# One-hot rows of the layers formed on GpSimd, behind the gathers, in place of VectorE

## The chip, the cores and the metric

The kernel runs on one core of a Trainium2 chip. The metric is the time of one execution on the device in microseconds (us). The kernel before took 15385.09 us, the median of 3 runs (15372.33 to 15392.76).

## What is computed

A graph of 12,500 nodes with 32 channels and 400,000 edges, sorted by destination. First comes one equivariant message pass (L0), then three spline-convolution layers (L1), each followed by a batch norm. Reduced to what matters here, for one of the three layers:

```python
basis, wi = _basis(edge_attr)                 # 8 corners of a 4x4x4 grid of taps
z = einsum('nc,kco->nko', x, W)
msg = sum over s of basis[:, s, None] * z[src, wi[:, s]]
agg = segment_sum(msg, dst) / max(count, 1)   # one sum per destination node
x = _bn(leaky(agg + x @ R + b) + x)           # the third layer has no leaky
```

Every edge needs its source's row `x[src]` (a gather), and every edge's message must be added to its destination's node (the segment sum).

## The kernel before, in words

Edges are cut into 3125 tiles of 128, one edge per partition. A step works on 32 tiles, so each phase has 98 steps: one phase of L0 and three layers of L1, 392 steps in all. The kernel can run a wide or a narrow program, chosen by the data; these inputs take the narrow one.

The segment sum is done by TensorE. A tile's destinations lie in a window of J = 16 nodes (slots), so each edge has a slot number of 0 to 15, and a one-hot row of 16 says which slot it is. In a layer VectorE multiplies one-hot rows with the outer product of the spline weights (`bm`, L1237) and the weights with the gathered rows (`xm`, L1254), four tiles (a chunk `ch`) at a time, eight chunks in a step; TensorE multiplies the two (L1547), ScalarE copies the product to SBUF (L792), and TensorE applies the taps of the step before (L1570). A scan on VectorE (L961 to L970) joins windows that span tiles.

The source rows come by gathers on GpSimd (POOL, L571): one indirect DMA per tile, into `xg`, which has two buffers (`par`), each of four quarters of eight tiles. A quarter of the buffer is free when VectorE has made `xm` of the same quarter two steps before (`xm_ready`). In a layer two tiles of a step (the last one of quarter 1 and of quarter 3) are not gathered but picked by TensorE (`pick_products`, L1559) and VectorE (L1197, L1246, L1250), so that a layer's step has 30 gathers, and a step of L0 has 32.

The slot number is kept in two parts in `meta` (channels 3 and 4, a quarter and a place). At the start of each step VectorE joins them (`slot`, L1204 in a layer, L1038 in L0) and compares them with 0 to 15 for all 32 tiles at once (`onehot`, L1215 in a layer, L1045 in L0). SP loads `idx` and `meta` ahead of the steps (L410 to L426). All engines' orders are written out by hand; waits are semaphores.

Of the kernel before, what the change touches and what calls it, by code (L numbers as in the profile page):

```python
# [27 lines left out]
P = 128  # L28
# [39 lines left out]
def graph_kernel(nc, nodes, edges, a, out):  # L68
# [8 lines left out]
    META = 9  # L77
# [18 lines left out]
    with ctx:  # L96
# [39 lines left out]
        window4 = sb("window4", [P, NB])  # L136
# [4 lines left out]
        w4_col = sb("w4_col", [P, 1])  # L141
# [23 lines left out]
        slot = sb("slot", [P, STEP])  # L165
        onehot = sb("onehot", [P, STEP, CH])
# [14 lines left out]
        xt = sb("xt", [P, 2, BANK])  # L181
# [6 lines left out]
        BIG = max(TABLES_AT + 3 * NI, 3 * TILES, 2 * S_F + XM_F + 16 * P, 2 * WB * ROW0 + 3 * NODE_F, (ATTR + 9 + 2 * META) * P)  # L188
# [6 lines left out]
        quarter_t = big[:, TABLES_AT + NI:TABLES_AT + 2 * NI]  # L195
        place_t = big[:, TABLES_AT + 2 * NI:TABLES_AT + 3 * NI]
        dst_i = place_t.bitcast(I32)
        counted = quarter_t
# [9 lines left out]
        slot_i = big[:, (at + 1) * P:(at + 3) * P].bitcast(I32)  # L208

        table_f = big[:, (at + 3) * P:(at + 8) * P]  # L210
        src_t = big[:, (at + 8) * P:(at + 9) * P].bitcast(I32)
        meta_flat = big[:, (at + 9) * P:(at + 9 + META) * P]
# [23 lines left out]
        picked, at = part(at, (J, CH))  # L236
        assert at <= BIG

# [116 lines left out]
        def sync_program(sp, path):  # L355
            STEPS = path.steps
            if path.narrow:
# [3 lines left out]
                sp.dma_start(meta[:, 0, 5:META, :], a["sh_t"][:, 0:1, :, :].rearrange("p n c i -> p (n c) i")  # L361
# [9 lines left out]
            else:  # L371
# [18 lines left out]
                def store_block(b):  # L390
                    sp.wait_ge(rad_in, 16 * (b + 1))
                    sp.dma_start(rad_items[ds(b * P, P), :], attr_r[:, 7 * P:15 * P]).then_inc(rad_stored, 16)
                    sp.wait_ge(item_out, 4 * (b + 1))
# [12 lines left out]
            sh_table = a["sh_t"] if path.narrow else meta_items[:, :, 5:META, :]  # L406
# [11 lines left out]
            def load_meta(i, par, used, table, first, end):  # L418
# [4 lines left out]
                sp.dma_start(meta[:, par, 3:5, :], meta_items[:, ds(i, 1), 3:5, :].rearrange("p n c i -> p (n c) i")  # L423
# [20 lines left out]
            def store_tables():  # L444
# [3 lines left out]
                with nc.allow_non_contiguous_dma(reason="the channels of an iteration lie together"):  # L448
                    sp.dma_start(by_step[:, :, 3, :], quarter_t.rearrange("p (n i) -> p n i", i=STEP)
                                 ).then_inc(meta_stored, 16)  # L450
                    sp.dma_start(by_step[:, :, 4, :], place_t.rearrange("p (n i) -> p n i", i=STEP)
# [3 lines left out]
                sp.wait_ge(meta_stored, 32)  # L455
# [12 lines left out]
            def load_slots():  # L468

                sp.sem_inc(loads_go, 1)  # L470
                sp.dma_start(meta[:, 0, 3:5, :], meta_items[:, 0:1, 3:5, :].rearrange("p n c i -> p (n c) i")
                             ).then_inc(meta_loaded[0], 16)
# [5 lines left out]
            else:  # L478
# [4 lines left out]
                load_meta(0, 0, 0, sh_table, 5, META)  # L483

            def l0_loads(i, par, twice, more=True):
# [4 lines left out]
                load_meta(i, par, 0 if early and i < 2 else i - 1, sh_table, 5, META)  # L490
# [37 lines left out]
            def layer_loads(l, i, par, twice):  # L528
# [3 lines left out]
                load_meta(i, par, (l + 1) * STEPS if early else (l + 1) * STEPS + i - 1, coord_table, 0, 3)  # L532
# [35 lines left out]
        def pool_program(pool, path):  # L568
# [26 lines left out]
            def gather_sources(table, phase, par, twice, group_free, rest=STEP, picked_in=()):  # L595
                pool.wait_ge(idx_loaded[par], 16 * phase * steps_of(path, par) + 8 * twice)
                pool.sem_inc(gathers_go, 1)
                for q in range(4):
# [3 lines left out]
                    for r in range(QUART):  # L602
                        s = QUART * q + r
                        if s >= rest or q in picked_in and r == PICK:
                            continue
                        gather(xg[:, par, s, :], table, idx[:, par, s:s + 1]).then_inc(x_in[par][q], 16)
# [34 lines left out]
            for l in range(LAYERS):  # L641
                pool.wait_ge(x_stored, 16 * WB * (l + 1))

                def layer_gathers(i, par, twice):
# [4 lines left out]
                    gather_sources(x_rows, l + 1, par, twice, free, padded if last else STEP, path.picks)  # L649
# [22 lines left out]
        def scalar_program(act, path):  # L672
# [3 lines left out]
            def copy_block(b):  # L676
                act.wait_ge(item_tr, b + 1)
                if due(b):
# [6 lines left out]
                nc.scalar.copy(meta_t[:, :, 8, :], ps[:, 2, 0:P].rearrange("p (n i) -> p n i", n=4)  # L685
                               ).then_inc(item_out, 1)
                nc.scalar.copy(src_t, ps[:, 2, P:2 * P]).then_inc(item_out, 1)
# [149 lines left out]
        def vector_program(dve, path, steps_before):  # L837
# [10 lines left out]
            def narrow_tables():  # L848
# [4 lines left out]
                link(v.tensor_scalar(first_dst, first_dst, HALF.bit_length() - 1, (HALF // GROUP).bit_length() - 1,  # L853
                                     ALU.arith_shift_right, ALU.arith_shift_left))
                link(v.tensor_scalar(quarter_t.bitcast(I32), dst_i, NG.bit_length() - 1, None, ALU.arith_shift_right))
                link(v.tensor_tensor(quarter_t, quarter_t.bitcast(I32), first_dst, ALU.subtract))
                link(v.tensor_scalar(place_t.bitcast(I32), dst_i, NG - 1, None, ALU.bitwise_and))
                link(v.tensor_copy(place_t, place_t.bitcast(I32)))
# [23 lines left out]
            else:  # L882
# [23 lines left out]
                link(v.tensor_scalar(window4[:, used], tile_of[:, used], float(TILES), float(1 << 20), ALU.is_ge,  # L906
# [3 lines left out]
                v.scalar_tensor_tensor(window4[:, used], tile_of[:, used], float(NG), window4[:, used], ALU.mult,  # L910
# [7 lines left out]
                LINKS = 4  # L918

                def table_block(b):  # L920

                    if due(b):
                        dve.wait_ge(attr_in, 16 * b)
                        dve.wait_ge(rad_in, 16 * b)
                        dve.wait_ge(rows_ready, 3 * b)
                    v.tensor_copy(w4_col[:], window4[:, ds(b, 1)]).then_inc(dve_step, 1)
# [8 lines left out]
                    v.tensor_scalar(slot_i[:, 0:P], dst_r, NG.bit_length() - 1, None, ALU.arith_shift_right  # L935
                                    ).then_inc(dve_step, 1)
                    v.tensor_scalar(slot_i[:, P:2 * P], dst_r, NG - 1, None, ALU.bitwise_and).then_inc(dve_step, 1)
                    v.tensor_copy(table_f[:, 0:3 * P], attr_r[:, 0:3 * P]).then_inc(rows_ready, 1)
                    dve.wait_ge(dve_step, base + b * LINKS + 4)
                    v.tensor_scalar(table_f[:, 3 * P:4 * P], slot_i[:, 0:P], w4_col[:, 0:1], None, ALU.subtract  # L940
                                    ).then_inc(rows_ready, 1)
                    v.tensor_copy(table_f[:, 4 * P:5 * P], slot_i[:, P:2 * P]).then_inc(rows_ready, 1)
# [37 lines left out]
            MASKS = 1  # L980
# [20 lines left out]
            def l0_step(i, par, twice, prior, with_scan, with_count=False):  # L1001
# [4 lines left out]
                def features(g):  # L1006
# [5 lines left out]
                    sh0 = meta[:, par, 5, its]  # L1012
                    sh1 = meta[:, par, 6:9, its].rearrange("p i n -> p n i")
# [18 lines left out]
                for q4 in range(4):  # L1032
                    at = at + G0
                    features(q4)
                    if q4 == 0:
                        if due(i):
                            sum_inputs(i - 1, 7)
                        v.scalar_tensor_tensor(slot[:], meta[:, par, 3, :], float(GROUP), meta[:, par, 4, :], ALU.mult, ALU.add  # L1038
                                               ).then_inc(dve_step, 1)
                        at = at + MASKS  # L1040
                        dve.wait_ge(dve_step, at)

                        if due(i):
                            dve.wait_ge(deg_done, i)
                        v.tensor_tensor(onehot[:, :, 0:J], slot[:].unsqueeze(2).to_broadcast([P, STEP, J]),  # L1045
# [25 lines left out]
            l0_step(1, 1, 2, base0 + MASKS + 4 * G0, True)  # L1071
            per0 = MASKS + 4 * G0 + SCAN
# [114 lines left out]
            LINKS1 = 8  # L1187

            def l1_step(l, i, par, twice, prior, with_scan):
# [14 lines left out]
                v.scalar_tensor_tensor(slot[:], meta[:, par, 3, :], float(GROUP), meta[:, par, 4, :], ALU.mult, ALU.add  # L1204
# [517 lines left out]
```

## Time and profile before

| | us |
|---|---|
| median of the 3 timed runs | 15385.09 |
| the three runs | 15372.33 to 15392.76 |
| span of the profiled execution | 20957.9 |
| PE, DVE, ACT, POOL busy in that span | 15299.0, 11387.0, 3304.1, 11380.3 |

No time of its own is given for the profiled execution beside its span, and the span is a third longer than any timed run. Durations below come from the profiled execution; the metric is the timed median. Lines as L571 are those of the kernel before.

### The profile page before, as it was taken

The page shows a single profiled execution, that of the slowest core. Times are in us where ns is not written, and L with a number is a line of the kernel's source. Part 1 is how long each engine was busy: PE and PEld are TensorE (multiplying, and loading weights), DVE is VectorE, ACT ScalarE, POOL GpSimd, SP SyncE. Part 2 cuts the span into 40 slices and gives each one's busy share as a digit, 9 for nine tenths or more (in the row PEclk, how much of TensorE's full clock was granted, in tenths as well). Part 3 has the DMA queues.
Part 4 walks back from the last instruction along what each step waited for, and adds up shares of the span by engine and source line. Part 5 has one row for each costly group of instructions (what it writes and reads, how often), then busy time and mean ns, then how long its engine had stood idle before and what let it go on. Part 6 is the DMA issues. An engine that isn't in the chain of part 4 may idle for free.

```text
span 20957.9 us, 179979 instructions
## 1 busy us (share of the span) xinstructions
PE 15299.0 (73%) x55111; PEld 8212.8 (39%) x55111; DVE 11387.0 (54%) x19145; ACT 3304.1 (16%) x4009; POOL 11380.3 (54%) x12003
## 2 busy tenths in 40 slices
PE   7788888888866767676666676667666676766676
PEld 3333333333333444443433343444443343434343
DVE  4556666656655555555545555555555555555555
ACT  1111111111111111111111111111111111111111
POOL 5445555555545555555545555555554555555554
PEclk7666666666678888888878888888887888888888
DMA  1000000000010000000010000000001000000000
GB/s 33 13 14 15 15 15 15 15 14 15 15 24 16 16 16 16 16 16 16 16 23 16 17 16 16 16 16 16 17 16 23 16 16 16 16 16 16 16 16 22
DMA packets 886190, 353.06 MB, mean 17 GB/s; under 512 B 604191, under 2 KB 877680, under 8 KB 885872
## 3 DMA queue, kind: packets, MB, share of 16 engines
q0 software_dynamic: 386208, 210.78, 5.9%
q1 hardware_dynamic: 329276, 112.29, 2.3%
q10 hardware_dynamic: 170644, 29.29, 0.8%
q8 instruction: 23, 0.38, 0.0%
q14 instruction: 39, 0.32, 0.0%
HBM read 314.88 MB, written 36.56 MB: 17 GB/s over the span
## 4 chain that ended last, share of the span: by engine, by line
PE 51%; another core or an unknown queue 28%; issue 14%; ACT 3%; DVE 3%; ACTq 1%; DMA 0%; POOL 0%; DVEq 0%; SPq 0%; POOLq 0%
PE ps L1547 17%; PE ps L1559 16%; PE ps L1459 5%; PE ps L1570 4%; PE ps L1475 3%; ACT big L792 2%; PE ps L1448 2%; PE ps L1442 2%; DVE big L1056 1%; PE ps L1432 1%; ACT big L710 1%; ACTq L802 1%; ACT big L700 0%; PE ps L1414 0%
## 5 line engine op out<-in xcount | busy, mean ns | idle before, releaser
L571 POOL DMA_INDIRECT xg<-x_rows,idx x8790 | 8316.4, 946 | 6310.6 <-DVE big L1254 3682.7
L1547 PE MATMUL ps<-big 128*128 128x256 f32 x18816 | 5050.5, 422 | 1286.7 <-ACT big L792 1250.4
L1237 DVE TENSOR_TENSOR big<-ps,onehot 128x1024 f32<-128x1024 f32 x2352 | 2864.7, 1218 | 5084.9 <-remote 3417.8
L1547 PEld LDWEIGHTS ps<-big 128*128 128x128 f32 x18816 | 3863.2, 211 | 3111.9 <-issue 2581.3
L571 POOL DMA_INDIRECT xg<-in_x,idx x3125 | 2974.6, 952 | 2806.5 <-DVE big L1026 1826.0
L1570 PE MATMUL ps<-big,w_taps 128*32 128x512 f32 x9408 | 1544.9, 734 | 3060.8 <-issue 2851.8
L792 ACT COPY big<-ps 128x1024 f32<-128x1024 f32 x2352 | 2353.5, 1013 | 8828.4 <-PE ps L1547 5318.7
L1559 PE MATMUL ps<-xw,big 128*128 128x512 f32 x8232 | 3671.5, 597 | 50.5 <-issue 23.2
L1459 PE MATMUL ps<-w,big 65*128 65x256 f32 x6272 | 2498.1, 541 | 126.9 <-DVE big L1056 85.6
L1559 PEld LDWEIGHTS ps<-xw,big 128*128 128x128 f32 x8232 | 1543.4, 190 | 2006.9 <-issue 1981.1
L1459 PEld LDWEIGHTS ps<-w,big 65*128 65x128 f32 x6272 | 1566.0, 267 | 1875.0 <-issue 1562.7
L1254 DVE TENSOR_TENSOR big<-ps,xg 128x512 f32<-128x512 f32 x2352 | 1604.9, 682 | 20.2
L1570 PEld LDWEIGHTS ps<-big,w_taps 128*32 128x32 f32 x9408 | 214.4, 119 | 3541.2 <-issue 3541.1
L1056 DVE TENSOR_TENSOR big<-ps,big 128x384 f32<-128x384 f32 x3136 | 1583.3, 545 | 0.0
L990 DVE TENSOR_REDUCE big<-ps 128x32 f32<-128x512 f32 x784 | 538.8, 687 | 1854.2 <-remote 1052.7
L1475 PE MATMUL ps<-big,onehot 128*32 128x512 f32 x6272 | 1208.6, 854 | 0.4 <-DVE big L1056 0.4
L1448 PE MATMUL ps<-big,w 128*128 128x512 f32 x784 | 662.8, 942 | 515.5 <-ACT big L700 515.5
L1246 DVE TENSOR_TENSOR big<-ps,col_hot 128x512 f32<-128x512 f32 x588 | 403.0, 685 | 930.6 <-PE ps L1559 641.3
L710 ACT ACTIVATE big<-ps,b 64x512 f32<-64x512 f32 x784 | 535.2, 683 | 2065.5 <-PE ps L1448 810.2
L1053 DVE TENSOR_TENSOR big<-ps,big 128x256 f32<-128x256 f32 x1568 | 650.8, 415 | 355.9 <-remote 316.4
L1442 PE MATMUL ps<-big,w 16*128 16x512 f32 x784 | 600.6, 854 | 247.0 <-ACT big L710 193.9
L700 ACT ACTIVATE big<-ps,b 128x512 f32<-128x512 f32 x392 | 269.3, 687 | 2922.7 <-remote 1396.1
(139 smaller groups left out, 6620.8 us busy)
## 6 DMA issues: line engine op xcount, KB each, us to landing
xg<-x_rows,idx POOLq DMA_INDIRECT x8790
xg<-in_x,idx POOLq DMA_INDIRECT x3125
row_of<-pick_rows SPq DMA_DIRECT2D x294, 128.0 KB
agg_rows<-rts ACTq DMA_DIRECT2D x294, 64.0 KB
meta<-in_coord_t SPq DMA_DIRECT2D x294, 48.0 KB
big<-in_rad SPq DMA_DIRECT2D x196, 64.0 KB
meta<-meta_items SPq DMA_DIRECT2D x392, 32.0 KB
idx<-in_src_t SPq DMA_DIRECT2D x392, 16.0 KB
```

The lines of the kernel that those rows point to most:

```text
L571: return nc.gpsimd.indirect_dma_start(out=dst_tile, out_offset=None, in_=table, in_offset=bass.IndirectOffsetOnAxis(ap=index, axis=0))
L792: nc.scalar.copy(S[:, par, :, 4 * ch:4 * ch + 4, :].rearrange("p k n s -> p n k s"), ps[:, two, :].rearrange("p b (n k s) -> p (b n) k s", ...
L1056: pr_done = v.tensor_tensor(pr[:, h, 1:4], tpw[:, h, 1].unsqueeze(1).to_broadcast([P, 3, 16, MUL]), two[:, h, 1:4].unsqueeze(3).to_broadca ...
L1237: v.tensor_tensor(bm[:, ring], hat_outer[:, its].rearrange("p n c b -> p n (c b)").unsqueeze(3) .to_broadcast([P, 4, 16, J]), onehot[:, it ...
L1254: v.tensor_tensor(xm[:, ring], hat[:, its, 0, :].unsqueeze(3).to_broadcast([P, 4, GROUP, CH]), xg[:, par, its, :].unsqueeze(2).to_broadcas ...
L1442: nc.tensor.matmul(ps[:, 0, :], w1[:], rad[0:2 * MUL, f // 2 % 2, four, :].rearrange("p q f -> p (q f)"), start=True, stop=True).then_inc( ...
L1448: nc.tensor.matmul(ps[:, 0, :], w2[:], h1_s, start=True, stop=True).then_inc(h2_ready[f % 2], 1)
L1459: tr = nc.tensor.matmul(ps[:, TPW[p], 256 * h:256 * h + 256], h2_s[0:HID + 1, f % 2, h, p * P:p * P + P], w3[:], start=True, stop=True)
L1475: tr = nc.tensor.matmul(ps[CH * m:CH * m + CH, SUMS[e % 2], :], onehot[:, 2 * q + h, :], prod[:, q % 8, h, :], start=True, stop=True, tile ...
L1547: tr = nc.tensor.matmul(ps[:, 2 * (ch % 2) + r // 2, 256 * (r % 2):256 * (r % 2) + 256], xm[:, at].rearrange("p a c -> p (a c)"), bm[:, at ...
L1559: tr = nc.tensor.matmul(ps[:, 6, :], row_hot[:, k, b, :], xw[:, b, :], start=(b == 0), stop=(b == WB - 1))
L1570: tr = nc.tensor.matmul(ps[CH * c:CH * c + CH, 7, :].rearrange("p (s i) -> p i s", s=J), w_taps[:, l, 4 * t + c, :], S[:, par, 4 * t + c], ...
```

## The change

The slot number is kept in one table (one channel of `meta` fewer), so that no step has to join two parts. In L0 VectorE still compares all tiles at once. In the three layers VectorE's comparison goes: GpSimd compares, one tile per instruction, eight instructions behind the gathers of each quarter, into an `onehot` that now has two buffers. VectorE waits for them ahead of every second `bm`. GpSimd now waits for `meta` as well as `idx` at a step's start, and SP waits for the one-hot rows two steps back before it loads `meta` over them. The buffer `xt` moves into the shared tile `big` to make room.

```diff
-    META = 9
+    META = 8
...
             def load_meta(i, par, used, table, first, end, made=0):
...
                 sp.sem_inc(loads_go, 1)
+                if due(made):
+                    sp.wait_ge(onehot_ready, made)
+                    sp.sem_inc(loads_go, 1)
-                sp.dma_start(meta[:, par, 3:5, :], meta_items[:, ds(i, 1), 3:5, :].rearrange("p n c i -> p (n c) i")
+                sp.dma_start(meta[:, par, 3:4, :], meta_items[:, ds(i, 1), 3:4, :].rearrange("p n c i -> p (n c) i")
                              ).then_inc(meta_loaded[par], 16)
...
-            def gather_sources(table, phase, par, twice, group_free, rest=STEP, picked_in=()):
+            def gather_sources(table, phase, par, twice, group_free, rest=STEP, picked_in=(), with_hots=False):
                 pool.wait_ge(idx_loaded[par], 16 * phase * steps_of(path, par) + 8 * twice)
                 pool.sem_inc(gathers_go, 1)
+                if with_hots:
+                    pool.wait_ge(meta_loaded[par], 2 * loads(path, par, phase, twice))
+                    pool.sem_inc(gathers_go, 1)
                 for q in range(4):
...
+                    if with_hots:
+                        for s in range(QUART * q, QUART * q + QUART):
+                            hot = nc.gpsimd.tensor_scalar(onehot[:, par, s, 0:J], slot_ids[:], meta[:, par, 3, s:s + 1],
+                                                          None, ALU.is_equal)
+                        hot.then_inc(onehot_ready, 1)
...
             def l1_step(l, i, par, twice, prior, with_scan):
...
-                v.scalar_tensor_tensor(slot[:], meta[:, par, 3, :], float(GROUP), meta[:, par, 4, :], ALU.mult, ALU.add
-                                       ).then_inc(dve_step, 1)
-                dve.wait_ge(dve_step, prior + 1)
...
-                v.tensor_tensor(onehot[:, :, 0:J], ids_ps.unsqueeze(1).to_broadcast([P, STEP, J]),
-                                slot[:].unsqueeze(2).to_broadcast([P, STEP, J]), ALU.is_equal).then_inc(dve_step, 1)
...
+                    if ch % 2 == 0:
+                        dve.wait_ge(onehot_ready, STEPS + 4 * n1 + ch // 2 + 1)
                     v.tensor_tensor(bm[:, ring], hat_outer[:, its].rearrange("p n c b -> p n (c b)").unsqueeze(3)
                                     .to_broadcast([P, 4, 16, J]),
-                                    onehot[:, its, 0:J].unsqueeze(2).to_broadcast([P, 4, 16, J]), ALU.mult)
+                                    onehot[:, par, its, 0:J].unsqueeze(2).to_broadcast([P, 4, 16, J]), ALU.mult)
```

GpSimd's rows of one step in a layer of the narrow program, before (the even step behind the layer's loop; `x7` means seven like it):

```order
L571 DMA xg<-x_rows,idx 128x32 [waits idx_loaded0,xm_ready1]
L571 DMA xg<-x_rows,idx 128x32 x7
L571 DMA xg<-x_rows,idx 128x32 [waits xm_ready3]
L571 DMA xg<-x_rows,idx 128x32 x6
L571 DMA xg<-x_rows,idx 128x32 [waits xm_ready5]
L571 DMA xg<-x_rows,idx 128x32 x7
L571 DMA xg<-x_rows,idx 128x32 [waits xm_ready7]
L571 DMA xg<-x_rows,idx 128x32 x6
```

The same step on GpSimd, now:

```order
L572 DMA xg<-x_rows,idx 128x32 [waits idx_loaded0,meta_loaded0,xm_ready1]
L572 DMA xg<-x_rows,idx 128x32 x7
L612 TENSOR_SCALAR onehot<-slot_ids,meta 128x16 x8
L572 DMA xg<-x_rows,idx 128x32 [waits xm_ready3]
L572 DMA xg<-x_rows,idx 128x32 x6
L612 TENSOR_SCALAR onehot<-slot_ids,meta 128x16 x8
L572 DMA xg<-x_rows,idx 128x32 [waits xm_ready5]
L572 DMA xg<-x_rows,idx 128x32 x7
L612 TENSOR_SCALAR onehot<-slot_ids,meta 128x16 x8
L572 DMA xg<-x_rows,idx 128x32 [waits xm_ready7]
L572 DMA xg<-x_rows,idx 128x32 x6
L612 TENSOR_SCALAR onehot<-slot_ids,meta 128x16 x8
```

The 30 gathers stay as they were; 32 comparisons of 16 elements each and one wait have come into GpSimd's queue.

VectorE's rows at the start of a step in a layer's loop, up to the first `bm`, before (REGISTER_ALU and ISA rows carry registers and waits):

```order
L1204 SCALAR_TENSOR_TENSOR slot<-meta 128x32 [waits xm_ready7,meta_loaded0]
L1206 ISA
L1208 TENSOR_SCALAR ps<-meta 128x3x32 [waits dve_step]
L1209 REGISTER_ALU
L1211 SCALAR_TENSOR_TENSOR off<-ps,slot_ids 128x384 [waits meta_used]
L1211 SCALAR_TENSOR_TENSOR ps<-ps,slot_ids 128x384
L1215 TENSOR_TENSOR onehot<-ps,slot 128x32x16
L1217 REGISTER_ALU
L1218 SCALAR_TENSOR_TENSOR ps<-off,ps 128x384 [waits dve_step]
```

The same place on VectorE, now, and the first `bm` that follows some rows later:

```order
L1197 TENSOR_SCALAR ps<-meta 128x3x32 [waits xm_ready7,meta_loaded0]
L1198 REGISTER_ALU
L1200 SCALAR_TENSOR_TENSOR off<-ps,slot_ids 128x384 [waits meta_used]
L1200 SCALAR_TENSOR_TENSOR ps<-ps,slot_ids 128x384
L1204 ISA
L1205 SCALAR_TENSOR_TENSOR ps<-off,ps 128x384 [waits dve_step]
...
L1225 REGISTER_ALU [waits s_done0]
L1226 TENSOR_TENSOR big<-ps,onehot 128x1024 [waits onehot_ready]
```

The joining of `slot` and the comparison have gone from VectorE, and its `bm` now waits for GpSimd.

## Rows read from the trace of the kernel before

**Rows 1.** The page: span, busy time, and engines of the chain of waits

```profile
span 20957.9 us, 179979 instructions
PE 15299.0 (73%) x55111; PEld 8212.8 (39%) x55111; DVE 11387.0 (54%) x19145; ACT 3304.1 (16%) x4009; POOL 11380.3 (54%) x12003
PE 51%; another core or an unknown queue 28%; issue 14%; ACT 3%; DVE 3%; ACTq 1%; DMA 0%; POOL 0%; DVEq 0%; SPq 0%; POOLq 0%
```

**Rows 2.** Waits, longest first: us in total, times, longest (remote: releaser unseen)

```profile
DVE big L1237 <- remote: 3417.8, 295, 19.3
DVE big L990 <- remote: 1052.7, 173, 35.1
POOL xg L571 <- issue: 3506.5, 11069, 21.8
```

**Rows 3.** Timeline of a layer's step: start us, us, engine, idle before

```profile
7311.89 1.22 DVE L1237 TENSOR_TENSOR big<-ps,onehot 128x1024 f32<-128x1024 f32 x1 [12.23 <-remote]
...
7317.97 0.68 DVE L1254 TENSOR_TENSOR big<-ps,xg 128x512 f32<-128x512 f32 x1
...
7322.28 0.69 DVE L961 TENSOR_TENSOR goes<-carry,not_first 128x512 f32<-128x512 f32 x1 [3.62 <-PE ps L1570]
...
7324.56 1.22 DVE L1237 TENSOR_TENSOR big<-ps,onehot 128x1024 f32<-128x1024 f32 x1
...
7340.26 0.97 PE L1414 MATMUL ps<-fold,R 128*128 128x32 f32 x8
...
7341.19 0.94 POOL L571 DMA_INDIRECT xg<-x_rows,idx  x1 [0.30 <-issue]
...
7342.44 0.94 POOL L571 DMA_INDIRECT xg<-x_rows,idx  x1 [0.30 <-issue]
...
7343.69 0.94 POOL L571 DMA_INDIRECT xg<-x_rows,idx  x1 [0.30 <-issue]
...
7350.25 0.19 DVE L1228 TENSOR_TENSOR col_hot<-ps,pick_col 128x32 f32<-128x32 f32 x1
...
7353.24 0.27 ACT L799 COPY rts<-ps 128x128 f32<-128x128 f32 x1 [11.77 <-remote]
...
7362.42 1.23 DVE L1237 TENSOR_TENSOR big<-ps,onehot 128x1024 f32<-128x1024 f32 x1 [11.98 <-remote]
```

**Rows 4.** Groups of GpSimd: busy us, mean ns, idle before, releasers

```profile
L571 POOL DMA_INDIRECT xg<-x_rows,idx x8790 | 8316.4, 946 | 6310.6 <-DVE big L1254 3682.7 <-issue 2546.9 <-DMA x_rows<-xw 81.0
L571 POOL DMA_INDIRECT xg<-in_x,idx x3125 | 2974.6, 952 | 2806.5 <-DVE big L1026 1826.0 <-issue 959.6 <-DMA idx<-in_src_t 20.9
L571 POOL DMA_INDIRECT big<-agg_rows,whole_idx x21 | 22.1, 1051 | 286.9 <-DMA agg_rows<-rts 281.5 <-issue 5.5
L571 POOL DMA_INDIRECT big<-first_rows,whole_idx x7 | 6.6, 946 | 101.6 <-DMA first_rows<-rts 99.8 <-issue 1.8
```

**Rows 5.** Line L571: ns min/median/max, first and last start us

```profile
L571 POOL DMA_INDIRECT big<-agg_rows,run_idx x42: 942/1142/1439, 10864.4 to 20902.1; - x42
```

**Rows 6.** Windows of L0 and the first layer: PE, PEld, DVE, ACT, POOL, clock

```profile
84.00:5872.00 5788.00, 4945.76 (x15823) 2206.20 (x15823) 3480.64 (x8136) 819.36 (x1264) 2924.42 (x3084) 0.67 0.07 14
6021.00:10846.00 4825.00, 3389.32 (x12888) 1964.79 (x12887) 2554.09 (x3519) 808.97 (x880) 2715.47 (x2870) 0.84 0.09 16
```

**Rows 7.** Groups of VectorE, shapes apart: busy us, mean ns, idle before

```profile
L1215 DVE TENSOR_TENSOR onehot<-ps,slot 128x512 f32<-128x512 f32 x294 | 199.8, 680 | 0.0
L1204 DVE SCALAR_TENSOR_TENSOR slot<-meta 128x32 f32<-128x32 f32 x294 | 55.1, 187 | 0.0
L1038 DVE SCALAR_TENSOR_TENSOR slot<-meta 128x32 f32<-128x32 f32 x98 | 17.7, 181 | 0.0
L970 DVE COPY last<-R 128x16 f32<-128x16 f32 x294 | 54.0, 184 | 10.2
```

**Rows 8.** Timeline at the program's start: GpSimd's only non-DMA work

```profile
0.26 0.10 POOL L1713 MEMSET const-float32-0.0<- 128x1 f32 x1 [0.26 <-issue]
0.29 0.10 POOL L1713 MEMSET const-float32-1.0<- 128x1 f32 x1
```

More of the change, by code:

```diff
@@ L194, in graph_kernel @@
         base_f = big[:, TABLES_AT:TABLES_AT + NI]
[L195 to L198, printed above, removed]
+        slot_t = big[:, TABLES_AT + NI:TABLES_AT + 2 * NI]
+        dst_i = big[:, TABLES_AT + 2 * NI:TABLES_AT + 3 * NI].bitcast(I32)
+        counted = slot_t
         last_window = big[:, TILES:2 * TILES]
@@ L207, in graph_kernel @@
         src_f = big[:, at * P:(at + 1) * P]
[L208 to L212, printed above, removed]
+        table_f = big[:, (at + 1) * P:(at + 5) * P]
+        src_t = big[:, (at + 5) * P:(at + 6) * P].bitcast(I32)
+        meta_flat = big[:, (at + 6) * P:(at + 6 + META) * P]
         meta_t = meta_flat.rearrange("p (n c i) -> p n c i", n=4, c=META)
@@ L236, in graph_kernel @@
         picked, at = part(at, (J, CH))
+        assert at <= BIG
+        xt, at = part(TABLES_AT + 2 * NI, (2, BANK))
         assert at <= BIG
@@ L416, in load_indices, with load_meta @@
                 sp.dma_start(idx[:, par, :], src_table[:, ds(i * STEP, STEP)]).then_inc(idx_loaded[par], 16)
-            def load_meta(i, par, used, table, first, end):
+            def load_meta(i, par, used, table, first, end, made=0):
                 if due(used):
@@ L470, in load_slots @@
                 sp.sem_inc(loads_go, 1)
-                sp.dma_start(meta[:, 0, 3:5, :], meta_items[:, 0:1, 3:5, :].rearrange("p n c i -> p (n c) i")
+                sp.dma_start(meta[:, 0, 3:4, :], meta_items[:, 0:1, 3:4, :].rearrange("p n c i -> p (n c) i")
                              ).then_inc(meta_loaded[0], 16)
@@ L489, in l0_loads @@
                     load_indices(0, i + 1, 1 - par, twice)
-                load_meta(i, par, 0 if early and i < 2 else i - 1, sh_table, 5, META)
+                load_meta(i, par, 0 if early and i < 2 else i - 1, sh_table, 4, META)
                 load_carry(i - 1, 1 - par, 0 if early and i < 3 else i - 2)
@@ L603, in gather_sources @@
                         s = QUART * q + r
-                        if s >= rest or q in picked_in and r == PICK:
-                            continue
-                        gather(xg[:, par, s, :], table, idx[:, par, s:s + 1]).then_inc(x_in[par][q], 16)
+                        if not (s >= rest or q in picked_in and r == PICK):
+                            gather(xg[:, par, s, :], table, idx[:, par, s:s + 1]).then_inc(x_in[par][q], 16)
+                    if with_hots:
[3 more added lines that the diff above has]
+                        hot.then_inc(onehot_ready, 1)
             def window_totals(table, into, beside):
@@ L648, in layer_gathers @@
                             else lambda q: (xm_ready[2 * q + 1], l * STEPS + i - 1))
-                    gather_sources(x_rows, l + 1, par, twice, free, padded if last else STEP, path.picks)
+                    gather_sources(x_rows, l + 1, par, twice, free, padded if last else STEP, path.picks, True)
                 for i in range(2):
@@ L684, in copy_block @@
                                ps[:, 1, :].rearrange("p (c n i) -> p c n i", c=4, n=4)).then_inc(item_out, 1)
-                nc.scalar.copy(meta_t[:, :, 8, :], ps[:, 2, 0:P].rearrange("p (n i) -> p n i", n=4)
-                               ).then_inc(item_out, 1)
-                nc.scalar.copy(src_t, ps[:, 2, P:2 * P]).then_inc(item_out, 1)
+                nc.scalar.copy(src_t, ps[:, 2, 0:P]).then_inc(item_out, 1)
             if not path.narrow:
@@ L1011, in features @@
                     hv = xg[:, par, its, MUL:CH].rearrange("p n (u i) -> p n i u", i=3)
-                    sh0 = meta[:, par, 5, its]
-                    sh1 = meta[:, par, 6:9, its].rearrange("p i n -> p n i")
+                    sh0 = meta[:, par, 4, its]
+                    sh1 = meta[:, par, 5:8, its].rearrange("p i n -> p n i")
                     f_s = feat[:, its, :].rearrange("p n (s u) -> p n s u", s=4)
@@ L1393, in transpose_block @@
             def transpose_block(b):
[L1394 removed]
+                pe.wait_ge(rows_ready, 2 * (b + 1))
                 if due(b):
[L1396 to L1397 removed]
+                    pe.wait_ge(item_out, 3 * b)
+                for c in range(4):
                     nc.tensor.transpose(ps[:, c // 4, (c % 4) * P:(c % 4) * P + P], table_f[:, c * P:c * P + P],
                                         ident[:])
[L1400 removed]
+                for c in range(4, META):
                     nc.tensor.transpose(ps[:, c // 4, (c % 4) * P:(c % 4) * P + P],
[L1402 to L1403 removed]
+                                        attr_r[:, (c - 1) * P:c * P], ident[:])
+                nc.tensor.transpose(ps[:, 2, 0:P], src_f, ident[:]).then_inc(item_tr, 1)
             if not path.narrow:
```

81 lines of the change are left out of this document (30 added, 51 removed).

## The prediction

> **What bounds the kernel now.** I read the page first, then the waits, because the two disagree with the clock on the wall. The profiled execution spans 20957.9 us and the timed runs take 15385.09, so the profiled one holds 5573 us that the timed ones don't [rows 1]. The chain of waits gives 51% to PE and 28% to a releaser that it can't name. Taken at face value that says TensorE is the bound and GpSimd, busy 54%, is free to take more work. I don't take it so, for two reasons.
>
> First, where the extra time sits. The waits name a "remote" releaser for 3417.8 us ahead of L1237 and 1052.7 us ahead of L990 [rows 2]: 4470 us on VectorE alone, most of the 5573. The timeline shows what they are: TensorE's L1414 starts at 7340.26 and runs for 0.97 us, but the copy L799 on ScalarE, which waits for it, starts at 7353.24, 12.0 us after its end; VectorE is through with L1228 at 7350.44 and starts L1237 at 7362.42 [rows 3]. The matmuls' signals arrive late, in every step. As the timed runs have no room for that, I hold it for something that only the profiled execution has, and subtract it.
>
> Second, GpSimd's own rhythm. The gathers start at 7341.19, 7342.44 and 7343.69: 1.25 us apart, 0.94 busy and 0.30 of "issue" that no other engine causes [rows 3]. Over the program that is 11380.3 us busy [rows 1] and 3506.5 us of issue [rows 2], 14887 us that GpSimd needs for its 12,000 gathers whatever the others do. Beside it stands the idle time at the phase borders, where nothing can be gathered: 20.9 at the start, 81.0 for the layers' rows, 281.5 and 99.8 for the last sums of each phase [rows 4], and 20957.9 - 20902.1 = 56 behind the last gather [rows 5]: 539 us. The sum is 15426, within 0.3% of the 15385 (the border waits contain some of the late signals, so it should come out a little high). The waits for buffers (3682.7 and 1826.0, rows 4) must then be nearly gone in a timed run.
>
> Do the others fit under that? In a layer's step GpSimd needs 30 x 1.25 = 37.5 us. VectorE's step without the late signals: 7311.89 to 7318.65 for three chunks, 7322.28 to 7324.56 for the scan, 7324.56 to 7350.44 for the other five chunks and the preparation of the next: 34.9 us, or 38.5 with the 3.62 us wait for L1570 [rows 3]. TensorE is busy 3389 / 98 = 34.6 us a step at a granted clock of 0.84 [rows 6], and would need less at full clock. So in a layer GpSimd is the bound or shares it, with at most 1 us a step of slack. In L0 GpSimd needs 32 x 1.25 = 40 us, VectorE is busy 3481 / 98 = 35.5 [rows 6]: the same picture. TensorE's 50.5 us a step there is at clock 0.67; it can't hold in a timed run, since 98 x 50.5 and 294 x 37.5 with the borders is over 16,400.
>
> **The change part by part.**
>
> *Taken from VectorE.* In a layer L1204 and L1215, 0.19 and 0.68 us [rows 7], 294 times: 255 us of busy time. In L0 L1038, 0.18 us 98 times: 18 us. GpSimd's gathers hide both: VectorE waits for rows anyway. I cost this at 0. If that cover is gone, it is worth up to 273 us.
>
> *Added to GpSimd.* 32 comparisons per layer step, 294 steps: 9408 instructions of 128x16. They stand in the queue of the gathers, and the gather behind a block can't start before it, so that each microsecond of theirs is one of the program. The trace has none of them, so I bound one. From below: the memsets of one element at the start are 0.03 us apart [rows 8], 9408 x 0.03 = 282 us. From above: the 0.30 us between two gathers, which holds whatever GpSimd does to go from one instruction to the next [rows 3], 9408 x 0.30 = 2822 us. Nearest in shape is VectorE's copy of 128x16 at 0.184 us [rows 7]; a memset reads nothing, and this one reads two operands. I take 0.18: 9408 x 0.18 = 1693 us, 5.8 us a step.
>
> The Trainium skill, GPSIMD Engine Reference, section Performance pitfalls for Q7 kernels, gives about 102 cycles at 1.2 GHz for each read command, which doesn't overlap the one before. With two operands that would be an estimated 0.17 us per comparison and some 1,600 us in all; no row here shows it. The page's section When to use GPSIMD also says to keep elementwise work on VectorE, which speaks against the change.
>
> *Overlap.* If the first comparison of a block runs inside the 0.30 us that precede the next gather, 4 x 0.30 x 294 = 353 us are given back. I take 0 and keep 353 for the range.
>
> *Waits.* GpSimd's wait for `meta` at a step's start: SP loads it once VectorE has prepared step i-2, which comes before the `xm` of that step for which the same gather waits already. 0. SP's wait for one-hot rows two steps back: made long before. Queued behind it on SP are the loads of `meta`, picks and `carry`, all used a step later. 0. VectorE's wait ahead of `bm`: the block lies behind the quarter's last gather by 8 x 0.18 = 1.4 us, while `xm` right behind `bm` waits for the landing of that gather. It delays VectorE, which waits for GpSimd in any case, and counts once a phase, about 1 us each. `xt` in `big` and the one table fewer at the start: used before the layer's loop, and beside the first two steps' gathers. 0.
>
> Sum: 15385 + 1693 = **17,080 us** (+11%).
>
> **The rivals.**
>
> *The comparison costs nearly nothing* (under 0.10 us). For it: the memsets. With 0.03 the time is 15385 + 282 = 15,670; at 0.10 it is 16,330.
>
> *It costs more than 0.27*, because a switch between gathers and comparisons costs too, or each reads its scalar slowly. With 0.30 it is 18,210, and more beyond.
>
> *GpSimd has slack in a timed run* (the other sign). If the gathers' 0.30 us of issue were a product of the profile, as the late signals are, GpSimd would need 30 x 0.94 = 28.3 us of a step and the loop of VectorE and TensorE would set about 37 to 38. Up to (37.5 - 28.3) / 32 = 0.29 us a comparison would be hidden, and VectorE's 255 + 18 us come back in full at best: 15,112; the middle of this case is 15,250. Against it: the issue is 3506.5 / 11069 = 0.32 us on average [rows 2] where a single gap is 0.30, so it hardly moves while the late signals come and go, and the sum of 15426 would be a coincidence.
>
> *Nothing measurable*: the slack and the comparisons just cancel, 15,385.
>
> **How the numbers follow.** Comparison of 0.10 to 0.27 us with GpSimd as the bound: 0.60, 16,330 to 17,930. Under 0.10: 0.16. Over 0.27: 0.12. Slack with a gain: 0.08. Nothing: 0.04. The predicted time is the first case's, 17,080. The range reaches down to 0.06 us (15,950, which also covers 0.10 us with the overlap) and up to 0.31 us (18,300); I leave out the rest of the cheap case (0.06), what lies beyond 0.31 (0.04), and the two others (0.12), about 2 in 10. This kernel's runs lie within 0.13% of each other, so 0.2% tells a change from none. Faster 0.08, same 0.04, slower 0.88.
>
> **What the profile after would show.** GpSimd's row for the comparisons with starts some 0.18 us apart, and 8 of them between the last gather of a quarter and the first of the next. A gather's distance still 1.25 us inside a block. Steps of the profiled execution stay near 50 us, because the late signals hide the added 5.8 us, so that the span hardly grows while the timed runs do; the waits of L571 for VectorE shrink by roughly the comparisons' sum. If the timed runs don't grow, either the distance of the comparisons is near 0.03, or GpSimd wasn't the bound, and then the chain through VectorE was. The prediction is most likely to be wrong in the price of one comparison.

## The result, and the profile after

The changed kernel takes 18132.41 us, the median of 4 runs (18123.11 to 18141.16), against 15379.14 us for the kernel before, again 4 runs (15372.33 to 15392.76). The ratio is 1.1789, with a 95% interval of 1.1775 to 1.1804: 2753 us slower. The prediction was 17,080 us in a range of 15,950 to 18,300. The direction and the mechanism came as forecast. The size lies 1052 us above it, in the stretch of the rival that makes the comparison dear, to which the prediction gave a chance of 0.12.

The page of the kernel after: span, busy time of the engines, the chain of waits by engine and by line.

```profile
span 18135.5 us, 190405 instructions
PE 13975.1 (77%) x55111; PEld 7600.2 (42%) x55111; DVE 11117.4 (61%) x18456; ACT 3303.9 (18%) x4009; POOL 14298.6 (79%) x21411
POOL 73%; issue 19%; PE 4%; DVE 3%; POOLq 0%; DMA 0%; DVEq 0%; SPq 0%; ACT 0%; ACTq 0%
```

The span agrees with the timed runs, as that of [rows 1] did not, and the chain now names its bound: 73% GpSimd and 19% issue. GpSimd is busy 14298.6 us instead of 11380.3; VectorE has lost 270 us of busy time, and the time is none the shorter for it.

GpSimd's groups after (busy us, mean ns of one, idle before, releasers), which answer to [rows 4]:

```profile
L572 POOL DMA_INDIRECT xg<-x_rows,idx x8790 | 8398.8, 955 | 2584.1 <-issue 2507.6 <-DMA x_rows<-xw 76.5
L612 POOL TENSOR_SCALAR onehot<-slot_ids,meta 128x16 f32<-128x16 f32 x9408 | 2802.4, 317 | 37.9
```

The gathers of a layer do not wait for VectorE (3682.7 us in [rows 4]), and the comparisons take 2802.4 us. That those waits are gone is not the work of the change: a second profile of the kernel before, shown below, has none of them either.

One block on GpSimd after, in the timeline (start us, us, idle before):

```profile
10009.51 0.94 POOL L572 DMA_INDIRECT xg<-x_rows,idx  x1 [0.30 <-issue]
10010.47 2.39 POOL L612 TENSOR_SCALAR onehot<-slot_ids,meta 128x16 f32<-128x16 f32 x8
10013.02 1.03 POOL L572 DMA_INDIRECT xg<-x_rows,idx  x1 [0.16 <-issue]
10014.36 0.94 POOL L572 DMA_INDIRECT xg<-x_rows,idx  x1 [0.30 <-issue]
```

This is the whole loss. Without a block the second gather would start 1.25 us behind the first; here it starts 10013.02 - 10009.51 = 3.51 us behind it, 2.26 more. The gather behind the block has another 0.09 us to its successor (1.34 instead of 1.25). That makes 2.35 us a block, 0.294 us a comparison, and 9408 x 0.294 = 2766 us, against 2753 measured.

The longest waits after (us in total, times, longest):

```profile
ACT big L798 <- PE ps L1536: 11322.9, 2352, 21.4
DVE big L1226 <- POOL onehot L612: 6134.6, 1166, 7.6
POOL xg L572 <- issue: 3458.2, 11906, 0.3
```

One period of VectorE in a layer after, in the view of windows (us, then busy us of PE, PEld, DVE, ACT and POOL, granted clock, DMA share, GB/s):

```profile
10000.55:10047.43 46.88, 34.20 (x132) 19.50 (x132) 25.31 (x34) 8.27 (x9) 38.20 (x62) 0.86 0.11 17
```

A step is 46.88 us long, and GpSimd carries 62 instructions in it, 30 gathers and 32 comparisons; no other engine is busy for more than 34.2 of it.

VectorE's new wait ahead of `bm` is the longest that it has, 6134.6 us. It holds nothing up, since GpSimd's row is full without it. In the first experiment VectorE stands at `xm` instead, for the rows that it multiplies there.

### The profile page after: what moved, and what is told of

It reads as the page before. It is cut to its first block, busy times and chain, and to the rows that moved or that the text cites. A ratio compares the mean times of both kernels' runs of the same rounds, so it can differ in the third digit from the quotient of the medians.

```text
span 18135.5 us, 190405 instructions
## 1 busy us (share of the span) xinstructions
PE 13975.1 (77%) x55111; PEld 7600.2 (42%) x55111; DVE 11117.4 (61%) x18456; ACT 3303.9 (18%) x4009; POOL 14298.6 (79%) x21411
## 4 chain that ended last, share of the span: by engine, by line
POOL 73%; issue 19%; PE 4%; DVE 3%; POOLq 0%; DMA 0%; DVEq 0%; SPq 0%; ACT 0%; ACTq 0%
POOL xg L572 58%; POOL onehot L612 15%; PE ps L1448 2%; PE ps L1464 1%; DVE big L1049 1%; PE ps L1437 0%; PE ps L1431 0%; DVE big L994 0%; DVE big L1046 0%; DVE big L988 0%; PE ps L1536 0%; DVE R L966 0%; POOL big L572 0%; PE ps L1559 0%; PE ps L1548 0%
## 5 line engine op out<-in xcount | busy, mean ns | idle before, releaser
L572 POOL DMA_INDIRECT xg<-x_rows,idx x8790 | 8398.8, 955 | 2584.1 <-issue 2507.6
L1548 PE MATMUL ps<-xw,big 128*128 128x512 f32 x8232 | 4339.8, 686 | 3295.0 <-DVE big L1235 3289.2
L1226 DVE TENSOR_TENSOR big<-ps,onehot 128x1024 f32<-128x1024 f32 x2352 | 2865.7, 1218 | 6145.5 <-POOL onehot L612 6134.6
L1536 PE MATMUL ps<-big 128*128 128x256 f32 x18816 | 4470.3, 386 | 432.4 <-DVE big L1243 429.9
L1536 PEld LDWEIGHTS ps<-big 128*128 128x128 f32 x18816 | 3482.4, 190 | 1888.7 <-DVE big L1243 1078.3
L612 POOL TENSOR_SCALAR onehot<-slot_ids,meta 128x16 f32<-128x16 f32 x9408 | 2802.4, 317 | 37.9
L1448 PE MATMUL ps<-w,big 65*128 65x256 f32 x6272 | 1964.4, 443 | 103.2 <-DVE big L1049 96.2
L1448 PEld LDWEIGHTS ps<-w,big 65*128 65x128 f32 x6272 | 1248.3, 215 | 1439.5 <-issue 1189.0
L1559 PE MATMUL ps<-big,w_taps 128*32 128x512 f32 x9408 | 1256.9, 607 | 1.3 <-ACT rts L805 1.3
L1464 PE MATMUL ps<-big,onehot 128*32 128x512 f32 x6272 | 939.1, 674 | 1.0 <-DVE big L1049 1.0
L1239 DVE TENSOR_REDUCE xg<-big 128x32 f32<-128x512 f32 x588 | 607.3, 1033 | 20.2
L1190 DVE TENSOR_TENSOR big<-row_of,ps 128x896 f32<-128x896 f32 x588 | 610.4, 1079 | 0.0
```

The source lines that it names most:

```text
L572: return nc.gpsimd.indirect_dma_start(out=dst_tile, out_offset=None, in_=table, in_offset=bass.IndirectOffsetOnAxis(ap=index, axis=0))
L612: hot = nc.gpsimd.tensor_scalar(onehot[:, par, s, 0:J], slot_ids[:], meta[:, par, 3, s:s + 1], None, ALU.is_equal)
L1226: v.tensor_tensor(bm[:, ring], hat_outer[:, its].rearrange("p n c b -> p n (c b)").unsqueeze(3) .to_broadcast([P, 4, 16, J]), onehot[:, pa ...
L1448: tr = nc.tensor.matmul(ps[:, TPW[p], 256 * h:256 * h + 256], h2_s[0:HID + 1, f % 2, h, p * P:p * P + P], w3[:], start=True, stop=True)
L1464: tr = nc.tensor.matmul(ps[CH * m:CH * m + CH, SUMS[e % 2], :], onehot[:, 0, 2 * q + h, :], prod[:, q % 8, h, :], start=True, stop=True, t ...
L1536: tr = nc.tensor.matmul(ps[:, 2 * (ch % 2) + r // 2, 256 * (r % 2):256 * (r % 2) + 256], xm[:, at].rearrange("p a c -> p (a c)"), bm[:, at ...
```

## The experiments

**One part undone: the comparison back on VectorE.** The rest of the change stays (one table of slots, `xt` in `big`, two buffers of `onehot`, SP's wait for the one-hot rows, VectorE's wait ahead of `bm`). Only GpSimd's wait for `meta` goes with the comparisons; in the profile after, no gather is held by it.

```diff
-                    if with_hots:
-                        for s in range(QUART * q, QUART * q + QUART):
-                            hot = nc.gpsimd.tensor_scalar(onehot[:, par, s, 0:J], ...)
-                        hot.then_inc(onehot_ready, 1)
...
+                v.tensor_tensor(onehot[:, par, :, 0:J], ids_ps.unsqueeze(1).to_broadcast([P, STEP, J]),
+                                meta[:, par, 3, :].unsqueeze(2).to_broadcast([P, STEP, J]), ALU.is_equal
+                                ).then_inc(onehot_ready, 4)
```

> The changed kernel with one part undone: VectorE compares all 32 tiles at once again (one instruction of 0.68 us a step), while the single slot table, the two one-hot buffers, the waits on onehot_ready and xt in the shared tile stay. Theory (GpSimd's queue is the bound, the 9408 comparisons are the whole loss): all of it comes back, 15385 within 0.5%, perhaps up to 25 us under it since L0 has one small VectorE instruction a step fewer; a gather to gather step of 37.5 us. Rival (the waits, the meta load behind the one-hot rows, or xt cost part of it): it stays above 15460.

Measured: 15383.82 us beside 15386.34 of before, ratio 0.9999 (0.9989 to 1.0009). The theory held. All of the loss is in the comparisons on GpSimd, and the other parts together are worth nothing, the joining of `slot` that VectorE is spared among them. Its waits and a piece of VectorE's timeline:

```profile
POOL xg L572 <- issue: 3629.6, 11910, 0.3
DVE big L1241 <- DMA xg<-x_rows,idx: 2623.8, 864, 5.3
```

```profile
10016.53 1.21 DVE L1224 TENSOR_TENSOR big<-ps,onehot 128x1024 f32<-128x1024 f32 x1
10021.26 0.69 DVE L1241 TENSOR_TENSOR big<-ps,xg 128x512 f32<-128x512 f32 x1 [3.53 <-DMA xg<-x_rows,idx]
```

With the one-hot rows at hand VectorE stands for 3.53 us at `xm` for the gathered rows. That is the cover that the prediction set against VectorE's 273 us.

**GpSimd's load in the kernel before, raised by one gather.** One tile of a layer's step is picked by TensorE instead of two, so that a step has 31 gathers.

```diff
-PICKS = (1, 3)
+PICKS = (3,)
```

> The kernel before with one picked tile a step instead of two: one gather more on GpSimd (31), one pick product less on TensorE (about 6.2 us at full clock) and one selection less on VectorE (about 2.8 us). Theory (GpSimd was the bound before the change already, at 1.25 us a gather): 294 x 1.25 = 367 us more, 15750. Rival (GpSimd had slack of about 1 us a step or more, the loop of VectorE and TensorE was the bound): the same or faster, 15385 or below.

Measured: 15746.13 us, ratio 1.0238 (1.0221 to 1.0255), 360 us more, where 294 more gathers of 1.249 us make 367; the theory held. Work added to GpSimd's queue comes out in the time nearly one for one, in a kernel without any comparison: GpSimd bounds the kernel before.

**GpSimd's load lowered by one gather, TensorE's raised by one pick.** Three tiles are picked, so that a step has 29 gathers, TensorE has one pick product more and VectorE one selection more (`big` is made a little larger).

```diff
-PICKS = (1, 3)
+PICKS = (1, 2, 3)
```

> The kernel before with three picked tiles a step instead of two (29 gathers), and a shared tile that is 832 elements longer. GpSimd would need 29 x 1.25 = 36.2 us, 1.25 less; TensorE has a pick product of 6.2 us more on top of its 32 or so at full clock, VectorE 2.8 us more on top of about 35. Theory (the bound passes to TensorE and VectorE): 39 us or more a step, 15385 + 294 x 1.5 = 15800 or more. Rival (the others still fit under GpSimd): 294 x 1.25 = 367 us less, 15020.

Measured: 15415.82 us beside 15371.28, ratio 1.0028 (1.0017 to 1.004). Neither expectation held. The chain and the waits of this kernel:

```profile
PE 75%; POOL 14%; issue 5%; DVE 4%; DMA 0%; ACT 0%; POOLq 0%; SPq 0%; DVEq 0%; ACTq 0%
DVE big L1247 <- PE ps L1560: 2439.4, 588, 5.0
```

The bound goes over to TensorE, at nearly the same length of a step: 37.51 us instead of 37.45 (L1205, which joins `slot` once a step, starts at 9995.17 and four steps on at 10145.19). A window of one step (columns as above), in which TensorE has no free moment, at a granted clock of 1.00, the full one:

```profile
10000.00:10037.45 37.45, 37.45 (x148) 21.38 (x146) 28.58 (x40) 8.27 (x9) 27.38 (x29) 1.00 0.12 22
```

So with three picks TensorE fills the step that GpSimd fills with two. More work on GpSimd is lost in full; one gather less, bought with a pick on TensorE, gains nothing. What one gather less would give without more work for TensorE no run tests.

**The kernel before, profiled once more.**

> The kernel before, unchanged, for one more profiled execution. Theory: the late signals of TensorE belong to a single profiled execution, not to this kernel, and come or go with it: the span is near 15,370 us, a layer's step 37.45 us and the waits of L1237 for an unseen releaser are gone. Rival: the kernel before has them whenever it is profiled: the span is near 20,960 us again and the step near 50 us.

Measured: one execution of 15374.67 us, with a span of 15372.9. The theory holds: the late signals come and go with the profiled execution. None of the ten experiments' profiles, nor that of the changed kernel, has a wait for an unseen releaser. The page (busy, then the chain):

```profile
PE 13720.1 (89%) x55111; PEld 7519.5 (49%) x55111; DVE 11333.8 (74%) x19145; ACT 3305.8 (22%) x4009; POOL 11391.5 (74%) x12003
POOL 66%; issue 23%; PE 5%; DVE 4%; DMA 1%; POOLq 0%; SPq 0%; DVEq 0%; ACT 0%; ACTq 0%
```

Its waits for issue and its group of the layers' gathers:

```profile
POOL xg L571 <- issue: 3624.8, 11894, 0.3
L571 POOL DMA_INDIRECT xg<-x_rows,idx x8790 | 8294.7, 944 | 2752.9 <-issue 2677.9 <-DMA x_rows<-xw 75.0
```

The gathers of a layer are 1.249 us apart and a step takes 37.45 us, 30 x 1.249 = 37.47. TensorE was named for 51% in [rows 1] and is named for 5% here: the same kernel, and another engine as its bound.

**The price of one comparison: other instructions in its place.** Four kernels change only what stands in the block. The first compares 4 of the 16 slots, the second uses a constant for the edge's slot, the third is a memset, the fourth a copy of the table of slots. None of the four forms the right one-hot rows; the number and place of the instructions are those of the change.

```diff
-nc.gpsimd.tensor_scalar(onehot[:, par, s, 0:J], slot_ids[:], meta[:, par, 3, s:s + 1], None, ALU.is_equal)
+nc.gpsimd.tensor_scalar(onehot[:, par, s, 0:4], slot_ids[:, 0:4], meta[:, par, 3, s:s + 1], None, ALU.is_equal)
```

> The changed kernel with each comparison cut to 4 of the 16 slots (the other 12 are never compared and stay 0): same number of instructions, a quarter of the elements. Theory (the price of 0.29 us is nearly all per instruction; the runs so far give 0.41 and 0.55 us for 128 elements, so about 2 to 3 ns an element at most): 12 elements x 2 to 3 ns x 9408 = 230 to 340 us less, 17790 to 17900. Rival (a good part goes by elements): below 17400.

Measured: 17896.14 us, ratio 1.1639 (1.162 to 1.1659). The ratio falls by 0.015 of 15,371 us, 231 us or 0.025 us a comparison for 12 elements fewer: 2.0 ns an element. The theory held (17790 to 17900). The 16 elements are worth 0.033 us of the 0.29; the rest is paid for each instruction, whatever its width.

```diff
-nc.gpsimd.tensor_scalar(onehot[:, par, s, 0:J], slot_ids[:], meta[:, par, 3, s:s + 1], None, ALU.is_equal)
+nc.gpsimd.tensor_scalar(onehot[:, par, s, 0:J], slot_ids[:], float(s % J), None, ALU.is_equal)
```

> The changed kernel with each comparison against a constant in place of the slot number read from SBUF: same instructions and elements, one operand less to read (so the one-hot rows aren't those of the edges). Theory (the read of the per-partition scalar is a good part of the 0.29 us): 0.08 to 0.12 us less each, 9408 x 0.1 = 940 us less, about 17200. Rival (the fixed part is the dispatch, the scalar comes with it for nothing): 18132 within 0.5%.

Measured: 18154.44 us, ratio 1.1803 (1.1783 to 1.1822), as long as with the edge's slot (1.1789). A constant in place of the scalar from SBUF saves nothing. The theory fell here. GpSimd's row of this kernel:

```profile
L612 POOL TENSOR_SCALAR onehot<-slot_ids 128x16 f32<-128x16 f32 x9408 | 2274.2, 250 | 454.4
```

Each comparison is shown as 250 ns long instead of 317, and the idle time before them has grown from 37.9 to 454.4 us. The busy column alone would call it a gain of 528 us, which the time does not have: a block of eight takes 2.42 us, as long as before.

```diff
-nc.gpsimd.tensor_scalar(onehot[:, par, s, 0:J], slot_ids[:], meta[:, par, 3, s:s + 1], None, ALU.is_equal)
+nc.gpsimd.memset(onehot[:, par, s, 0:J], 0.0)
```

> The changed kernel with each comparison replaced by a memset of the same 128x16 elements, which reads nothing (all one-hot rows stay 0). It is the lower bound that the prediction took for the price of a comparison, 0.03 us from the memsets at the start of the program. If memsets here too follow each other by 0.03 us: 9408 x 0.03 = 282 us over the kernel before, 15670. Rival (an instruction of GpSimd costs 0.1 us or more whatever it does, and the four memsets at the start only looked close): 16300 or more.

Measured: 15741.71 us, ratio 1.0238 (1.0221 to 1.0255), 370 us over before or 0.039 us a memset, a little over the theory's 0.03.

```diff
-nc.gpsimd.tensor_scalar(onehot[:, par, s, 0:J], slot_ids[:], meta[:, par, 3, s:s + 1], None, ALU.is_equal)
+nc.gpsimd.tensor_copy(onehot[:, par, s, 0:J], slot_ids[:])
```

> The changed kernel with a copy of the table of slots (128x16, one operand read, nothing compared) in place of each comparison; the one-hot rows then hold 0 to 15 for every edge and the sums are not those of the reference. It parts the step between the memset (0.039 us each, 15,742 us) and the comparison (0.29 us each, 18,132 us). Theory: what costs is reading from SBUF at all, so that a copy costs as much as a comparison, 0.25 to 0.29 us, 17,740 to 18,130 us. Rival A: the comparison itself is dear and a copy is as cheap as a memset, 0.04 to 0.08 us, 15,750 to 16,130. Rival B: the price is one part for the read and one for the arithmetic, in the middle: near 0.16 us and 16,900.

Measured: 16576.23 us beside 15377.39, ratio 1.0777 (1.0759 to 1.0795), 1199 us or 0.127 us a copy. Rival B, with the price in two parts, comes nearest; theory and rival A fall. The blocks of the kernel with memsets, and of the one with copies:

```profile
10000.19 0.94 POOL L572 DMA_INDIRECT xg<-x_rows,idx  x1 [0.30 <-issue]
10001.13 0.45 POOL L612 MEMSET onehot<- 128x16 f32 x8
10001.75 0.95 POOL L572 DMA_INDIRECT xg<-x_rows,idx  x1 [0.16 <-issue]
```

```profile
10002.16 0.94 POOL L572 DMA_INDIRECT xg<-x_rows,idx  x1 [0.30 <-issue]
10003.11 1.14 POOL L612 COPY onehot<-slot_ids 128x16 f32<-128x16 f32 x8
10004.41 0.97 POOL L572 DMA_INDIRECT xg<-x_rows,idx  x1 [0.16 <-issue]
```

With memsets, going over from gathers to other work and back costs next to nothing: their block lengthens the way from gather to gather by 0.31 us in all (10001.75 - 10000.19 = 1.56 instead of 1.25), and VectorE is spared its comparison in this kernel too. Of the 0.293 us of a comparison 0.039 comes with a memset, 0.088 more with a copy that reads 16 elements, and 0.166 more with the comparison itself. By the lengths of the blocks alone the last step is (2.39 - 1.14) / 8 = 0.156 us.

**Fewer, wider instructions.** Per quarter one subtraction of 128x128 and, behind a wait for it, one comparison with zero, in place of eight comparisons.

```diff
-                        for s in range(QUART * q, QUART * q + QUART):
-                            hot = nc.gpsimd.tensor_scalar(onehot[:, par, s, 0:J], ...)
-                        hot.then_inc(onehot_ready, 1)
+                        nc.gpsimd.tensor_tensor(onehot[:, par, mine, 0:J], ..., ALU.subtract).then_inc(col_ready, 1)
+                        pool.wait_ge(col_ready, ...)
+                        nc.gpsimd.tensor_scalar(onehot[:, par, mine, 0:J], onehot[:, par, mine, 0:J], 0.0,
+                                                None, ALU.is_equal).then_inc(onehot_ready, 1)
```

> The changed kernel with the eight comparisons of a block replaced by two instructions of 128x128: a subtraction and a comparison with 0, with a wait between them. Theory (a comparison costs about 0.29 us mostly per instruction, little per element): a block falls from 2.35 to about 1.0 us (0.3 fixed each and 128 elements at some ns), 1.3 x 1176 = 1,500 us back, about 16600. Rival (the cost goes by elements, 16 of them in 0.29 us): 128 elements twice are no cheaper than eight times 16, 18100 or more.

Measured: 17120.58 us, ratio 1.113 (1.1112 to 1.1149). The direction came as expected, the time about 500 us above the expected 16600. GpSimd's rows:

```profile
L618 POOL TENSOR_SCALAR onehot<-onehot 128x128 f32<-128x128 f32 x1176 | 641.5, 545 | 229.4 <-POOL onehot L612 229.4
L612 POOL TENSOR_TENSOR onehot<-slot_ids,meta 128x128 f32<-128x128 f32 x1176 | 486.5, 414 | 26.1
L572 POOL DMA_INDIRECT xg<-x_rows,idx x8790 | 8447.7, 961 | 2968.8 <-issue 2894.5 <-DMA x_rows<-xw 74.3
```

The same 128 elements per partition of a quarter cost 0.41 + 0.20 of wait + 0.55 us instead of 2.39. The comparison of 128x128 takes 0.545 us where one of 128x16 takes 0.29, 2.3 ns for each of the 112 elements more (1.8 against the 0.35 that a 128x16 takes by itself, below); that is near the 2.0 from the narrow one: most of a small comparison is a fixed price. Of the 500 us, the last of these rows holds 387: the gathers' idle time for issue is 2894.5 us instead of 2507.6 after. It stands ahead of the gathers behind some blocks, up to 1.70 us at once. Which instruction takes it stays open.

**The comparisons spread out.** Each comparison stands right behind its gather, instead of eight in a block.

```diff
-                    if with_hots:
-                        for s in range(QUART * q, QUART * q + QUART):
+                        if with_hots:
                             hot = nc.gpsimd.tensor_scalar(onehot[:, par, s, 0:J], ...)
-                        hot.then_inc(onehot_ready, 1)
+                            if r == QUART - 1:
+                                hot.then_inc(onehot_ready, 1)
```

> The changed kernel with each comparison right behind its own gather in place of eight in a block. Theory (each instruction takes its turn in the queue, wherever it stands): a gather keeps 0.3 us around it of which some may overlap with a comparison; between 18132 and 32 x 0.04 us x 294 = 380 us less, 17750 to 18150. Rival 1 (the 0.30 us between two gathers is idle time that a comparison can fill): nearly all comes back, below 16000. Rival 2 (a change between gather and comparison costs something each time): above 18300.

Measured: 18468.39 us, ratio 1.2004 (1.1984 to 1.2025), which is 336 us over the block. The theory and rival 1 fell; the time is in the stretch of rival 2.

```profile
10000.32 1.03 POOL L572 DMA_INDIRECT xg<-x_rows,idx  x1 [0.17 <-issue]
10001.39 0.35 POOL L611 TENSOR_SCALAR onehot<-slot_ids,meta 128x16 f32<-128x16 f32 x1
10001.91 1.03 POOL L572 DMA_INDIRECT xg<-x_rows,idx  x1 [0.17 <-issue]
```

From gather to gather it is 1.59 us, 0.34 over the 1.25. The 0.30 of issue is not free room in which a comparison could hide. 0.04 + 0.17 of it stay, the gather grows from 0.94 to 1.03, and the comparison takes 0.35 by itself where it takes 0.30 in a block. So a change between gathers and comparisons does cost something: there are 8790 of them here instead of 1176, and 336 us over 7614 more make 0.044 us each. In the changed kernel that is 1176 x 0.044 = 52 us of the 2753.

## Why the prediction was right in kind and low in size

**The bound.** The prediction read [rows 1] against itself: TensorE named for 51%, and still GpSimd as the bound, at 1.25 us a gather. The extra gather (360 us of 367), the second profile of before (66% GpSimd, 23% issue) and a step of 30 x 1.249 us show it. Its sum of 14887 for gathers and issue is 11391.5 + 3624.8 = 15016 us in the clean profile, 129 more, and all that stands beside it is 15372.9 - 15016 = 357 us instead of 539, 182 less. So that the sum met the timed run within 0.3% is in part luck: two errors of opposite sign. The at most 1 us of slack in a step is next to none: the extra gather of 1.249 us came out as 360 / 294 = 1.22 us a step. TensorE is near behind, since one more pick fills its step.

**The late signals.** They belonged to one profiled execution. Subtracting them was right; what made them stays open, as no other profile here has any. That they are signals of matmuls is a reading of [rows 3], which no run tests.

**What VectorE is spared.** Costed at nothing. For `slot` that is measured (0.9999 with the comparison back and `slot` still gone). For the comparison of 0.68 us it follows from GpSimd's row: the kernel with memsets spares VectorE the comparison as well, and it is 370 us over before, its blocks being worth 1176 x 0.31 = 365, so nothing came back.

**The waits.** Costed at nothing. A step after is 46.89 us, and GpSimd's row alone fills it: 22 distances of 1.249, 4 of 1.34 behind a block, 4 of 3.52 over one, 46.9 in all. None of the new waits holds a gather.

**The term that was too small: the price of a comparison.** "I take 0.18" was the likeliest of the bounds 0.03 and 0.30. It is 2753 / 9408 = 0.293, near the upper end, and 0.113 x 9408 = 1063 us are the miss. That the range held is luck in part. Its upper bound came from the gathers' gap, which has nothing to do with a comparison: a comparison by itself between two gathers takes 0.35. The case beyond 0.27 got 0.12, and its reasons are not the cause: a switch between gathers and comparisons is 0.044 us a block, and a constant in place of the scalar leaves the time as it is. VectorE's copy of 128x16, from which 0.18 was taken [rows 7], says nothing of GpSimd in either direction: a copy on GpSimd costs 0.127 and a comparison 0.293. The memsets of [rows 8] gave a lower bound that held, far below anything that reads and computes.

The Trainium skill, GPSIMD Engine Reference, section Performance pitfalls for Q7 kernels, gives about 102 cycles for a read command, which at the 1.2 GHz of the page's section Specifications is an estimated 0.085 us. That agrees with what a copy, which reads one tensor, costs over a memset: 0.127 - 0.039 = 0.088 us, though no run shows that this is the read. The prediction's estimate of 0.17 us counted a second read for the scalar. The runs do not bear that out, since a constant saves nothing. The 0.166 us by which a comparison exceeds a copy with the same tensor read has no cause shown here.

**The overlap.** Taken as 0, with 353 us kept for the range. The block does start inside the gap, 0.02 us behind the gather's end, and 0.16 stay behind it, so that 0.12 of the 0.30 comes back; the longer next gather takes 0.09 of that away again. Net it is 0.03 x 4 x 294 = 35 us.

**What the profile after was to show.** Eight comparisons between gathers, and 1.25 us inside a block, came so. "Steps of the profiled execution stay near 50 us" and a span that hardly grows did not. That took the late signals for a property of profiling this kernel, and they were not there: the steps are 46.9 us and the span equals the timed runs.

## What to carry to other kernels

When a profile's span is far from the timed runs, don't read its chain of waits: find the engine whose rhythm, counted over the program, gives the timed length, and profile once more. Work moved to the engine that paces the kernel costs nearly its full length however idle the engine looks, and small comparisons on GpSimd are paid by the piece: 16 elements per partition cost 0.29 us, 128 cost 0.55. A price is best bounded by an instruction of the same engine and the same kind of operation; here one of another engine told nothing of it, and a memset only that it is more than a memset's.

## What the runs showed of the hardware beyond that

- On GpSimd, 128x16 in 32-bit floats, a piece inside a block of eight, as it comes out in the time: memset 0.039 us, copy 0.127, comparison with a scalar 0.293. By itself between two gathers the comparison costs (18468.39 - 15386.34) / 9408 = 0.328.
- In a layer an indirect gather of 128 rows behind another takes 1.25 us from start to start in every kernel that GpSimd bounds here, 0.94 busy and 0.30 idle. Behind a block of comparisons the idle part is 0.16 and the gather is as long as 1.03; behind memsets they are 0.16 and 0.95.
- VectorE is not slowed by the comparisons on GpSimd: the multiplication into `bm` takes 1218 ns on average after and 1217 ns in the second profile of before.
- TensorE's mean granted clock was higher where TensorE stood idle less: 0.866 after (busy 77% of the span), 0.923 in the second profile of before (89%), 0.959 with three picks (97%).
- One profiled execution had VectorE wait for an unseen releaser 295 times ahead of L1237, up to 19.3 us, and a span of 20957.9 us; the second one of the same kernel had no such wait and a span of 15372.9.
